# V's late groups between head 0's maxima, packed diagonal key tiles, mask on VectorE, projection with eight x places

**Profiler page.** How to read it: one execution, slowest core, us unless ns; L and a number is a source line. 1 busy time by engine, 2 the same in 40 slices (tenths; PEclk the granted TensorE clock), 3 DMA queues, 4 the chain that set the end, 5 groups by cost and what they waited for, 6 DMA issues and landing times.

```text
span 3584.4 us, 49971 instructions; the slowest of 8 cores (3573.4 to 3584.4 us)
## 1 busy us (share of the span) xinstructions
PE 3376.1 (94%) x16124; PEld 1568.6 (44%) x16400; DVE 1643.9 (46%) x2141; ACT 1130.2 (32%) x2127; POOL 408.7 (11%) x659
## 2 busy tenths in 40 slices
PE   7998999999998659999999999999999999999996
PEld 3442455545554324444443444444444444444442
DVE  2106788888882424444443333215444444233313
ACT  1230677787777421111111111102111111111101
POOL 1000011111012411000000000111100000000010
PEclk9997899999999879999999999999999999999998
DMA  9622011111102364355567545775445566645581
GB/s 162 116 71 64 11 33 32 27 29 33 32 12 53 133 133 77 60 106 102 111 117 168 95 87 94 151 127 119 78 74 100 113 116 134 137 88 95 99 164 53
DMA packets 153498, 322.94 MB, mean 90 GB/s; under 512 B 22307, under 2 KB 82724, under 8 KB 150628
## 3 DMA queue, kind: packets, MB, share of 16 engines
q0 software_dynamic: 89456, 214.86, 36.3%
q1 hardware_dynamic: 63796, 104.86, 9.4%
HBM read 473.75 MB, written 51.38 MB: 147 GB/s over the span
## 4 chain that ended last, share of the span: by engine, by line
PE 88%; DMA 5%; DVE 2%; issue 2%; ACT 1%; POOL 1%; SPq 1%; DVEq 0%; ACTq 0%; POOLq 0%
PE ps L533 40%; PE ps L554 12%; PE ps L399 7%; PE ps L461 7%; PE ps L413 7%; PE ps L429 7%; PE ps L614 6%; DMA Tb<-T_scr 2%; DMA xo_t<-x_own 1%; DMA xb<-x_blk 1%; DMA x2fm_scr<-fm_stage 1%; DVE Mparts L855 1%; SPq L1295 1%; PE ps L465 1%; POOL xs_t L1178 1%
## 5 line engine op out<-in xcount | busy, mean ns | idle before, releaser
L533 PE MATMUL ps<-Tb,ring 128*128 128x512 bf16 x4013 | 906.1, 381 | 25.8 <-DMA Tb<-T_scr 18.2
L855 DVE TENSOR_REDUCE Mparts<-ps 128x1 f32<-128x1024 f32 (+3 forms) x640 | 665.5, 1062 | 127.9 <-PE ps L461 79.5
L653 ACT ACTIVATE PT<-ps 128x512 bf16<-128x512 f32 (+7 forms) x1280 | 597.4, 521 | 161.6 <-PE ps L429 76.2
L533 PEld LDWEIGHTS ps<-Tb,ring 128*128 128x128 bf16 x4096 | 401.6, 98 | 510.4 <-issue 32.3
L554 PE MATMUL ps<-x2fm_p,ring 128*128 128x512 bf16 x2007 | 441.8, 380 | 3.3 <-DVE zb L954 0.9
L461 PE MATMUL ps<-Kh,Qh 68*128 68x512 bf16 (+1 forms) x1152 | 356.4, 384 | 16.0 <-DVE Mparts L855 10.6
L429 PE MATMUL ps<-Qh,Kh 68*128 68x512 bf16 (+7 forms) x1280 | 357.0, 346 | 3.6 <-ACT PT L653 2.4
L413 PE MATMUL ps<-PT,V_all 128*65 128x512 bf16 (+8 forms) x1241 | 330.6, 344 | 17.7 <-ACT yst L665 13.3
L533 PE MATMUL ps<-Rb,ring 128*128 128x512 bf16 x1506 | 340.1, 379 | 1.6
L533 PE MATMUL ps<-Ra,ring 128*128 128x512 bf16 x1505 | 339.8, 379 | 1.6
L1064 DVE TENSOR_TENSOR u_t<-ps,p_t 128x512 f32<-128x512 f32 x64 | 44.3, 692 | 588.0 <-ACT p_t L757 588.0
(11 more groups left out here) (135 smaller groups left out, 2629.5 us busy)
## 6 DMA issues: line engine op xcount, KB each, us to landing
ring<-h1q POOLq DMA_DIRECT2D x128, 512.0 KB, 6.6
ring<-h2q POOLq DMA_DIRECT2D x128, 512.0 KB, 5.9
ring<-w1q POOLq DMA_DIRECT2D x64, 256.0 KB, 3.9
ring<-w2q POOLq DMA_DIRECT2D x64, 256.0 KB, 4.7
ring<-w3T POOLq DMA_DIRECT2D x32, 512.0 KB, 16.6
T_scr<-tst SPq DMA_DIRECT2D x30, 512.0 KB, 5.3
Tb<-T_scr SPq DMA_DIRECT2D x8, 1920.0 KB, 27.3
K_scr<-kst SPq DMA_DIRECT2D x16, 512.0 KB, 6.8
```

Source lines behind the costliest of these rows:

```text
L533: mm = e.matmul(bank(b), w[:, c, :], xT[:, c, :], start=(first and c == 0), stop=(c == 15), skip_group_check=not first)
L653: e.activation(PT[ti % NPT][:, q0:512], bank(4 + ti % 3, off=q0, n=512 - q0), ACT.Exp).then_inc(pt_ok, 1)
L855: e.reduce_max(Mparts[:, j, chn:chn + 1], bank(2 * (g % 2), n=width), axis=AX.X).then_inc(p1_red, 1)
```

**Timings so far.**

| | us |
|---|---|
| time, median of 3 (lowest to highest) | 3586.49 (3582.4 to 3667.54) |
| profiled execution: its own time | 3585.91 |
| profiled execution: span of the slowest core (core 6; all 8: 3573.4 to 3584.4) | 3584.4 |
| granted TensorE clock, mean of each core | 0.970 to 0.975 |
| TensorE busy, 0 to 90 / 90 to 280 / 500 to 1000 / 1000 to 1350 | 68.76 / 189.05 / 486.04 / 265.13 |
| VectorE busy, 500 to 1000 | 425.17 |
| first and last maxima reduction, head 0's 40 reductions | at 307 to about 353; the last of all at about 1103 |
| eviction of V, two for each group (V_all, 128x256) | 0.420 each |
| transposes of one tile of 128 rows in the projection (8 matmuls) | 1.03 |
| gates and hidden layers, from about 1320 to the end | TensorE 99% busy |

**Task.**

```python
def attention(x, W_attn, b_attn, W_proj, b_proj, temperature):     # x: [4, 4096, 1024]
    q, k, v = jnp.split(x @ W_attn + b_attn, 3, axis=-1)            # 16 heads of 64
    att = jnp.einsum('bqhd,bkhd->bhqk', q, k) / math.sqrt(64) / temperature
    bias = jnp.where(pos[None, :] <= pos[:, None], slopes[h] * (pos[None, :] - pos[:, None]), -inf)
    w = softmax(att + bias)
    return jnp.einsum('bhqk,bkhd->bqhd', w, v).reshape(B, T, C) @ W_proj + b_proj

def ffn(x):                                                         # w*: ternary, scales s*
    h = silu((x @ w1.T) * s1) * ((x @ w2.T) * s2)                   # 4096 wide
    h = gelu((h @ h1.T) * sh1)
    h = gelu((h @ h2.T) * sh2)
    return (h @ w3.T) * s3

x = layernorm(x + attention(x))
x = layernorm(x + ffn(x))
```

**Change tried.**

- The 32 groups of V for the key blocks 4 to 7 are taken out of the projections and made between head 0's maxima, six ahead of the first step and the others spread over the steps to the 38th, in banks 4 to 7.
- In the second phase the diagonal key tiles of 512 query columns go in pairs of complementary widths into one bank, with one exponential and one mask matmul for both: 68 units for a head where there were 80. Units are spread over the steps by the width of the maxima.
- The mask of the maxima is no longer added by a matmul of 256 columns; VectorE adds it as it takes the maximum.
- Projection: x is loaded straight into eight places, six of them early in the heads, and the bias is added in place; the last head is normalised alone, 512 columns at a time, with its reciprocals taken on VectorE from one partition; four places for x2; the transposed rows of the second half stay in SBUF and are stored once; the last four turns come inside the second gate group.

```diff
-            + v(5) + q(1) + k(6) + q(2) + k(7) + q(3) + v(6) + v(7))
+    return (k(0) + k(1) + v(0) + v(1) + k(2) + v(2) + k(3) + v(3) + q(0) + k(4) + k(5) + q(1)
+            + k(6) + q(2) + k(7) + q(3) + v(4) + v(5) + v(6) + v(7))
 
 
 QKV = _projections()
 NQKV = len(QKV)
+NLATE = 32
+NEARLY = NQKV - NLATE
+
+
+def late(g):
+
+    return 0 if g == 0 else min(NLATE, 6 + 26 * g // 38)
...
+def _units():
+
+
+    out = []
+    for J in range(4):
+        out += [(J, ((kt, 0, 0),)) for kt in range(8 * J)]
+        out.append((J, ((8 * J, 0, 0),)))
+        for i in (1, 2, 3):
+            small = 8 - i
+            out.append((J, ((8 * J + small, 64 * small, 0), (8 * J + i, 64 * i, 64 * i))))
+        out.append((J, ((8 * J + 4, 256, 256),)))
+    return out
+
+
 P1 = _maxima()
-P2 = [(J, kt) for J in range(4) for kt in range(8 * J + 8)]
+P2 = _units()
 NP1, NP2 = len(P1), len(P2)
 LAG = NP1 + 4
 STEPS = NP1 * H + LAG
 NPT = 8
-LAST_OF_J = [P2.index((J, 8 * J + 7)) for J in range(4)]
-
-
-def columns(J, kt):
-
-    return max(0, 64 * (kt - 8 * J))
+LAST_OF_J = [max(i for i, u in enumerate(P2) if u[0] == J) for J in range(4)]
+FIRST_OF_J = [min(i for i, u in enumerate(P2) if u[0] == J) for J in range(4)]
+
+
+def _spread():
+
+    work = [width + 160 for _, _, _, width in P1]
+    return [NP2 * sum(work[:st]) // sum(work) for st in range(NP1 + 1)]
...
-    xo_t = [at(f"xo_t{i}", (160 + 4 * i) * KB, [128, C], F32) for i in range(4)]
-    xs_t = [at(f"xs_t{i}", (176 + 4 * i) * KB, [128, C], F32) for i in range(4)]
+    bproj_bc = at("bproj_bc", 188 * KB, [128, C], F32)
+    xs_t = [at(f"xs_t{i}", (160, 164, 168, 172, 176, 180, 108, 200)[i] * KB, [128, C], F32)
+            for i in range(8)]
+    rl = [at(f"rl{i}", (184 + 2 * i) * KB, [128, 512], F32) for i in range(2)]
...
-    fm_stage = [at(f"fm_stage{i}", (64 + 2 * i) * KB, [128, 8, 128], BF16) for i in range(2)]
+    fm_q = at("fm_q", 112 * KB, [128, 8, 1024], BF16)
...
+        def v_group(v):
+            _, j, i = QKV[NEARLY + v]
+            if v < 4:
+                evicted(NEARLY - 4 + v)
+            else:
+                e.wait_ge(v_ev, v_done(NEARLY + v - 3))
+            for c in range(8):
+                mm = e.matmul(bank(4 + v % 4), xb[j % 4][:, c, 128 * (i // 2):128 * (i // 2) + 128],
+                              Wv[:, c, 512 * (i % 2):512 * (i % 2) + 512],
+                              start=(c == 0), stop=(c == 7))
+            mm.then_inc(qkv_mm, 1)
...
+            if g < NP1:
+                for v in range(late(g), late(g + 1)):
+                    v_group(v)
...
+                        mm = e.matmul(bank(b, off=at0, n=512 - q0),
+                                      Kh[h % 3][0:68, 128 * kt:128 * kt + 128],
+                                      Qh[h % 3][0:68, 512 * J + q0:512 * J + 512],
+                                      start=(kt == tiles[0][0]), stop=not masked)
+                    if masked and len(tiles) == 2:
+                        gap = tiles[1][2]
+                        out = psum[0:128, 512 * b:512 * b + 2 * gap].rearrange(
+                            "p (u s) -> p u s", s=gap)[:, :, 0:64]
+                        mm = e.matmul(out, id_bf[:], m2_sb[:], start=False, stop=True)
...
-                    masked = last and off + n == width
                     mm = e.matmul(bank(b + off // 512, n=n), Qh[h % 3][0:68, 128 * j:128 * j + 128],
                                   Kh[h % 3][0:68, k0 + off:k0 + off + n],
-                                  start=True, stop=not masked)
-                    if masked:
-                        mm = e.matmul(bank(b + off // 512, off=n - 256, n=256), id_bf[:],
-                                      m1_sb[:], start=False, stop=True)
...
-        e.wait_ge(wp_in, 32)
-        e.wait_ge(yn_ok, 7 * 4)
+        e.wait_ge(wp_in, 16)
         e.wait_ge(pt_ok, NP2 * H)
         e.wait_ge(mrow_ok, H)
-        for t in range(3):
-            project(t, range(7))
-        e.wait_ge(y_ev, 4 * H)
         for t in range(16):
             if t >= 6:
+                if t == 7:
+                    e.wait_ge(y_ev, 4 * H)
                 turn(t - 6)
             if t % 4 == 0:
-                e.wait_ge(yn_ok, 7 * 4 + t // 4 + 1)
-            project(t, range(7, 8) if t < 3 else range(8))
-        for t in range(10, 16):
-            turn(t)
-        e.wait_ge(z_ok, 32)
+                e.wait_ge(yn_ok, 8 * 4 + t // 4 + 1)
+            project(t, range(8))
+        turn(10)
+        turn(11)
...
+                        if p == 0 and b == 4 and idx == 1:
+                            e.wait_ge(z_ok, 32)
+                        if p == 0 and b == 6 and idx == 1:
+                            for t in range(12, 16):
+                                turn(t)
...
+                if last_chunk(j, k0, width):
+                    if 16 * h + j >= 2:
+                        before = 16 * h + j - 2
+                        e.wait_ge(p1_red, NP1 * (before // 16) + LAST_CHUNK[before % 16] + 1)
+                    e.tensor_tensor_reduce(out=mdump[j % 2][:, 0:width],
+                                           in0=bank(2 * (g % 2), n=width),
+                                           in1=m1_sb[:, 1024 - width:1024], scale=1.0,
+                                           scalar=NEG, op0=ALU.add, op1=ALU.max,
+                                           accum_out=Mparts[:, j, chn:chn + 1]
+                                           ).then_inc(p1_red, 1)
+                else:
+                    e.reduce_max(Mparts[:, j, chn:chn + 1], bank(2 * (g % 2), n=width),
+                                 axis=AX.X).then_inc(p1_red, 1)
...
+        for J in range(4):
+            k = 60 + J
+            e.wait_ge(y_ev, k + 1)
+            if J >= 2:
+                e.wait_ge(rc_st, 16 * (8 + J - 1))
+                e.wait_ge(rl_ok, J - 1)
+            e.reciprocal(rl[J % 2][32:33, :], yst[k % 3][32:33, :]).then_inc(rl_ok, 1)
...
+                if h == 15:
+                    cols = slice(512 * J, 512 * J + 512)
+                    e.wait_ge(rl_ok, J + 1)
+                    e.dma_start(out=rec_scr[7, 1:2, cols],
+                                in_=rl[J % 2][32:33, :]).then_inc(rc_st, 16)
+                    e.wait_ge(rc_st, 16 * (9 + J))
+                    e.dma_start(out=Rb_t[64:128, cols],
+                                in_=rec_scr[7, 1, cols][None, :].broadcast_to([64, 512])
+                                ).then_inc(R_in, 16)
+                    if J < 2:
+                        e.wait_ge(yc_ok, k + 1)
+                        summed(6 + J)
+                        e.wait_ge(xs_ok, 7 + J)
+                    e.wait_ge(R_in, 16 * (16 + J))
+                    e.wait_ge(yc_ok, k + 1)
+                    e.tensor_tensor(y_sb[64:128, 7, cols], y_sb[64:128, 7, cols],
+                                    Rb_t[64:128, cols], ALU.mult).then_inc(yn_ok, 1)
...
+            if h == 1:
+                e.wait_ge(bp_in, 16)
+                e.wait_ge(yc_ok, 8)
+                for t in range(6):
+                    summed(t)
...
+        def load_x(t):
+            e.dma_start(out=xs_t[t % 8][:],
+                        in_=x_own[128 * t:128 * t + 128, :]).then_inc(xt_in[t % 8], 16)
+
+        e.dma_start(out=bproj_bc[:],
+                    in_=b_proj[None, :].broadcast_to([128, C])).then_inc(bp_in, 16)
+        for t in range(6):
+            load_x(t)
...
+        for t in range(20):
+            if t < 8:
+                e.wait_ge(z_ok, 2 * t + 2)
+                load_x(t + 8)
+            if t >= 4:
+                e.wait_ge(x2_ok, t - 3)
+                e.dma_start(out=x2_scr[128 * (t - 4):128 * (t - 3), :],
+                            in_=x2t[t % 4][:]).then_inc(x2_st[t % 4], 16)
+        e.wait_ge(fm_ok, 16)
+        e.dma_start(out=x2fm_scr[:, :, 1024:2048].rearrange("c p m -> p c m"),
+                    in_=fm_q[:]).then_inc(fm_st, 16)
...
```

More of the change, by code:

```diff
@@ L295, in _build @@
     wp_in = sem("wp_in")
-    xt_in = [sem(f"xt_in{i}") for i in range(4)]
+    bp_in = sem("bp_in")
+    rl_ok = sem("rl_ok")
+    xt_in = [sem(f"xt_in{i}") for i in range(8)]
     xs_ok = sem("xs_ok")
@@ L306, in _build @@
     fm_ok = sem("fm_ok")
-    x2_st = [sem(f"x2_st{i}") for i in range(2)]
-    fm_st = [sem(f"fm_st{i}") for i in range(2)]
+    x2_st = [sem(f"x2_st{i}") for i in range(4)]
+    fm_st = sem("fm_st")
     w3s_in = sem("w3s_in")
@@ L379, in pe @@
                     mm.then_inc(qkv_mm, 1)
-        for g in range(8, NQKV):
+        for g in range(8, NEARLY):
             kind, j, i = QKV[g]
@@ L400, in pe @@
             mm.then_inc(qkv_mm, 1)
-        e.wait_ge(v_ev, v_done(NQKV))
-        e.wait_ge(kq_ev, kq_done(NQKV))
+        def v_group(v):
[9 more added lines that the diff above has]
+            mm.then_inc(qkv_mm, 1)
         def pv(h, i):
-            J, kt = P2[i]
+            J, tiles = P2[i]
             ti = NP2 * h + i
             e.wait_ge(pt_ok, ti + 1)
-            if kt == 0 and 4 * h + J > 0:
```

(96 more changed lines are left out.)

109 lines of the change are left out of this document (46 added, 63 removed).

**Outcome.** New time over old: 0.989, so faster.

The changed kernel takes 3555.23 us (median of 6, 3526.6 to 3900.02; the kernel before beside it 3583.7). The ratio is 0.989, with a 95% interval of 0.9854 to 0.9925: 1.1% faster, where 3456 us was forecast. The four executions that the ratio rests on took 3526.6 to 3557.86 us. The profiled execution took 3552.6 us.

The account below looks back on a forecast made before the run. VectorE was to bound head 0's maxima, TensorE the heads and the projection; 3586 - 30 (head 0) - 30 (heads 1 to 15) - 70 (projection to first gate) = 3456 us, between 3425 and 3500.

Parts of the forecast that it names:

- Head 0's maxima: First stage: V's last 32 groups fill TensorE's idle time and keep its clock near 1.0; about 30 us less.
- 70 us of work: In head 0, VectorE's 40 reductions, about 43 us, and 64 evictions, 27 us, were taken to set the time.
- TensorE's side of the sum: In head 0, TensorE's work was counted as V's last 32 groups: 256 matmuls, 56 us.
- Heads 1 to 15: Heads of about 50 us, TensorE at 97%: fewer mask matmuls save 2 us each, 30 us in all.
- priced at their columns, 1.8 us: In each head, the maxima's mask of 16 matmuls of 256 columns was taken to cost TensorE 1.8 us.
- the way to a slower kernel that was named: Masked maxima at half rate add about 12 us to each of 16 heads; VectorE becomes the bound, 3590 us.
- Projection to first gate: From the last P V matmuls to the steady gates, 157 us before: TensorE should bind; about 70 us less.
- 12 us of waits: Between the last P V and the gates, some 12 us of waits were added to 72 us of TensorE work.

Follow-up runs that it names:

- run 78: The 78 is head 1's us. Against the kernel with both pieces moved, bias addition left out for x tiles 8 to 15; ratio 0.9727 to the kernel before.

**Why the prediction was too hopeful.**

The change made the kernel 1.1% faster (0.989 of the time before, 0.9854 to 0.9925), 3555 us, where 3456 us and a range of 3425 to 3500 were forecast; an outcome within 2% had been given a chance of 0.04. The main cause is that two pieces of preparation, the early loads of x and the early additions of the bias, stopped TensorE in the heads, and that each stop was followed by a long stretch at half clock. With the loads issued behind head 0's row of maxima and the additions spread over six heads, and nothing else changed, the ratio was 0.9747 (0.9709 to 0.9784).

That still isn't the forecast. On the slowest cores of the profiled executions, the kernel with both moved took 88 us less than before where 130 were forecast: 32 in head 0, 9 in heads 1 to 15 and 50 in the projection, against 30, 30 and 70 (and 3 us more in the rest).

**Head 0's maxima (forecast 30 us less): the size was right, the bound in part.** V's last 32 groups went into the idle time of the maxima, the clock stayed at 1.00 almost to the end of the stage, and the maxima ended at 317 to 325 us instead of 350 to 354. VectorE was named as the bound, with 70 us of work. But TensorE was the fuller engine until V's groups had run out, and VectorE bound only the last few us. Core 5 of the changed kernel (TensorE, its weight loads, VectorE, ScalarE, GpSimd; clock; DMA):

```profile
260.00:280.00 20.00, 19.72 (x93) 8.75 (x92) 18.57 (x39) 0.00 (x0) 0.00 (x0) 1.00 0.01 3
280.00:300.00 20.00, 19.85 (x94) 8.79 (x93) 19.04 (x35) 0.00 (x0) 0.00 (x0) 1.00 0.00 1
```

TensorE's side of the sum held V's 56 us and left out the maxima's own matmuls, 34816 columns or some 15 us at 219 ns for 512. With them it comes to 71 us, by luck nearly VectorE's 70.

**Heads 1 to 15 (forecast 30 us less): this is the step that failed, twice.** The forecast was 15 heads at 2 us less each. First, that sum held the work of the engines and nothing of the new orders in two queues. SyncE issued the bias and six x tiles, 3.5 MB, just ahead of the 4 KB row that head 0's second phase needs; the row took 9.6 us instead of 1.7 to 3.3, and TensorE idled some 12 us. GpSimd added the bias to six tiles in a row, 13.9 us, ahead of the row sums' load, for whose reciprocals VectorE waits in program order, in front of the next maxima. The waits themselves are under 20 us. The half clock that came with them lasted 34 to 72 us from about 320 us on the eight cores, the wait included, and 10 to 99 us from about 460; on the slowest core it is the larger part of the loss. There, heads 1, 3 and 4 took 81.6, 78.5 and 66.8 us where undisturbed heads take 48.2, 82 us more in all; on a typical one 35 more. (Head 1 was disturbed before as well, at 51 to 60 us, when others took 49.3.) With the row's transfer issued first, head 1 took 57 to 74 us where it took 64 to 82, and with the additions spread over six heads, head 3 took 48.5 us on all cores where it took 58 to 79. So the additions' part is shown in full. The row's wait is shown too, but not how much of the stretch behind it is its doing: a stretch of 27 to 65 us stayed at 320 us without it. Because each core's stretches end at a different time and the slowest core is the metric, 65 us of gain on a typical core became 33 in the profiled execution.

On the clock, the runs decide between two readings: that it falls because TensorE works more densely, or because TensorE runs short of work. With both pieces moved it was at 1.00 for almost 700 us on every core, with the same work (busy share 96.4% on core 0). As the change came, it fell at the two stops and was still at 0.50 while TensorE was again 98 to 100% busy. So density does not lower it here, and the work after a gap pays. One long stop isn't needed: with the key tiles one to a bank, the clock fell to half for 21 us at 842 us, behind 20 us in which TensorE was busy for 18.2, and no wait near there was longer than 1.2 us.

The additions' 2.35 us each stood in the trace of before, and the queues' orders in the diff; what was missing was to ask what stands behind them in the same queue.

Second, an undisturbed head got 1.1 us shorter (49.3 to 48.2), not 2. The mask's 16 matmuls were priced at their columns, 1.8 us; with them alone put back on TensorE, in the kernel with both pieces moved, a head took 0.7 us more. VectorE takes the masked maximum at the rate of the plain one (1221 and 1223 ns for 1024 columns), so the way to a slower kernel that was named, masked maxima at half rate, did not come about. These rows are of the changed kernel, core 0, 600 to 1000 us:

```profile
L931 DVE TENSOR_REDUCE Mparts<-ps 128x1 f32<-128x1024 f32 x198 | 239.1, 1223 | 39.0 <-PE ps L521 35.2 <-issue 0.7
...
L924 DVE CUSTOM_DVE_ANT_0 mdump<-ps,m_sb 128x1024 bf16<-128x1024 f32 x34 | 41.5, 1221 | 4.2 <-PE ps L521 2.9 <-DVE Mparts L931 1.3
```

TensorE's busy share at 600 to 1000 us, in the kernel before and in the one with both moved, went from 97.2% to 96.4%, which is 46.5 us of 48.2 instead of 48.0 of 49.3 a head: 1.5 us of work less and 0.3 us of waits more. Even with both pieces moved, head 1 stays at 57 to 62 us (in one later run 78 on one core). V's groups run out there before VectorE has finished head 0, and TensorE has some 4 us of short waits for it; that these bring the clock down is argued from the order of time alone. And the last head's second phase, alone, takes 50 to 52 us where it took 44 to 46.

**Projection to first gate (forecast 70 us less): right in kind, 20 too much.** Measured from the last P V to the first hidden-layer product, so that the turns moved in between the gates count too, it is 325 us instead of 376. The eight x places and the late store did what was said, but 12 us of waits were allowed beside the matmuls, and there were 30 us for the cast of x2 alone. Behind them is the layer norm's chain of four-element instructions on VectorE: some took 2.2 us beside GpSimd's bias additions, and with those additions left out they were back at 0.16 to 0.17 us and the last P V to the first gate took 79 to 81 us instead of 88 to 91. The Trainium skill's page "SBUF — State Buffer", section "Who interferes with whom", says that a VectorE instruction with two SBUF inputs contends with a GpSimd instruction that reads SBUF, and calls the port pair that they share an exclusive lock. The trace agrees: of three slow ones in a row, at 1151 to 1159 us on core 0, the first and the last have two inputs and took 2.2 us each, just under the 2.35 us of one addition. The one between them has one tensor input (TENSOR_SCALAR) and took 2.2 us as well.

**What to carry to other kernels.**

Work that is moved early still stands in a queue: for every load or addition that is hoisted, look at what the same queue carries next, and whether the critical engine waits for that. Price a gap on TensorE not by its length alone but with the half-clock stretch behind it, and on eight cores by the longest such stretch of any core. Work taken from an engine that is 97% busy is worth its full time only if the engines that feed it can follow; here the mask's 1.8 us of columns brought 0.7.

**What the runs showed of the hardware.**

- A stretch with some 12 us of idle time on TensorE came with 34 to 72 us at half clock, a wait of 5 to 6 us with 10 to 99 us, and behind both TensorE was 98 to 100% busy while the clock was still at 0.50. The length differed from core to core in one execution: 10 us on core 6 and 99 on core 5 after the same kind of wait. In the kernel with one key tile to a bank the clock fell for 10 to 31 us where, on core 0, no wait was longer than 1.2 us.
- One 4 KB transfer took 9.6 us behind 3.5 MB of other loads of the same queue, which ran at 388 GB/s between 325 and 330 us, where such transfers took 1.7 and 3.3 us elsewhere; on the Trainium skill's page "DMA: Bandwidth & Descriptors", section "Two DMAs through the same engine are not ordered", descriptors within one queue of one engine start in order, and this trace agrees.
- VectorE's instruction that adds and takes the maximum in one pass ran from PSUM at the plain maximum's rate (1221 against 1223 ns for 1024 columns), with 83 ns more for reading its accumulator.
- Instructions of 128x4 elements on VectorE took up to 2.2 us beside GpSimd's additions of 128x1024 elements; without the additions such instructions took 0.16 to 0.17 us.
